# Attention with scores seven steps ahead in place of eight, the maxima's rows sent from ScalarE's queue, and chunk 3's sum behind a maxima split

**Trace summary.** The page is one execution under the profiler, slowest core; times in us unless marked ns, Lnnn a source line. Parts: engine busy times, 40 slices in busy tenths (PEclk is TensorE's granted clock), DMA queues, the critical chain, the costliest instruction groups (busy, mean ns, idle before and its releaser), DMA issues. The chain is left out here.

```text
span 467.2 us, 12474 instructions
## 1 busy us (share of the span) xinstructions
PE 408.2 (87%) x4812; PEld 306.2 (66%) x4812; DVE 263.4 (56%) x1038; ACT 213.5 (46%) x473; POOL 168.3 (36%) x239
## 2 busy tenths in 40 slices
PE   0898499999898786988888989879989998999996
PEld 0846499999547234545556666546785558999966
DVE  6462145555378675776766868224764444555535
ACT  1232045555332345665675877855513424555440
POOL 4127313333442573474256111105520751333330
PEclk9999689999999988998899999999998999999999
DMA  9998582000295142023003100000000114000025
GB/s 253 165 286 283 139 249 66 22 31 23 69 237 152 41 122 65 4 64 91 3 4 106 51 6 4 5 2 1 0 1 1 47 48 123 28 25 24 25 62 148
DMA packets 43146, 35.94 MB, mean 77 GB/s; under 512 B 4784, under 2 KB 37680, under 8 KB 42992
## 3 DMA queue, kind: packets, MB, share of 16 engines
q1 hardware_dynamic: 40368, 29.68, 25.2%
q0 software_dynamic: 2432, 5.00, 3.3%
q10 hardware_dynamic: 288, 0.47, 0.3%
HBM read 17.60 MB, written 11.05 MB: 61 GB/s over the span
## 5 line engine op out<-in xcount | busy, mean ns | idle before, releaser
L1195 DVE CUSTOM_DVE_ANT_0 att_shared_sg<-att_scores,masks 128x188 bf16<-128x188 f32 (+1 forms) x256 | 73.9, 345 | 28.9 <-PE att_scores L1335 26.1
L636 PE MATMUL m_bank<-m_xsT,m_expert_up 128*128 128x128 f32 x704 | 88.1, 281 | 0.0
L636 PEld LDWEIGHTS m_bank<-m_xsT,m_expert_up 128*128 128x128 f32 x704 | 84.7, 197 | 0.0
L1076 ACT ACTIVATE att_shared_aT<-att_turned 128x512 f32<-128x512 f32 (+1 forms) x128 | 67.8, 583 | 28.7 <-PE att_turned L1370 28.2
L171 POOL DMA_INDIRECT m_results<-expert_results,row_of_slot x44 | 42.2, 959 | 80.7 <-ACT expert_results L382 77.9
L530 DVE TENSOR_TENSOR m_aT<-m_bank,m_sg 128x512 f32<-128x512 f32 x44 | 30.4, 691 | 63.4 <-ACT m_sg L393 63.4
L646 PE MATMUL m_bank<-m_expert_down,m_aT 128*128 128x128 f32 x352 | 46.7, 276 | 1.0 <-DVE m_aT L530 1.0
L329 POOL DMA_INDIRECT m_sorted_rows<-h_rows,m_put_at x32 | 31.1, 972 | 37.3 <-DVE m_put_at L483 28.2
L1387 PE MATMUL att_out<-att_shared_aT,att_v_ones 128*16 128x128 f32 x992 | 41.0, 283 | 3.6 <-issue 1.8
L646 PEld LDWEIGHTS m_bank<-m_expert_down,m_aT 128*128 128x128 f32 x352 | 42.8, 192 | 1.4 <-DVE m_aT L530 1.4
L363 ACT ACTIVATE m_xsT<-m_bank 128x128 f32<-128x128 f32 x44 | 12.2, 277 | 67.7 <-PE m_bank L625 67.7
(11 more groups left out here) (187 smaller groups left out, 692.3 us busy)
## 6 DMA issues: line engine op xcount, KB each, us to landing
att_q_stack<-att_split SPq DMA_DIRECT2D x24, 128.0 KB
att_k_stack<-att_split SPq DMA_DIRECT2D x24, 128.0 KB, 2.5
m_sorted_rows<-m_xs SPq DMA_DIRECT2D x2, 1419.0 KB, 17.1
m_xs<-m_sorted_rows SPq DMA_DIRECT2D x4, 516.0 KB, 5.8
m_results<-zeros SPq DMA_DIRECT2D x2, 1024.0 KB, 8.9
z_rows<-m_results SPq DMA_DIRECT2D x8, 256.0 KB, 3.8
Wg<-L_ffn_Wg SPq DMA_DIRECT2D x1, 1792.0 KB, 21.6
Wu<-L_ffn_Wu SPq DMA_DIRECT2D x1, 1792.0 KB, 18.7
```

The costliest lines, as they stand in the source:

```text
L636: last = pe.matmul(bank_of[i % 2][:, P * c:P * c + P], wup[:, i % 2, k, P * c:P * c + P], xsT[:, i % 2, :], start=True, stop=True)
L1076: act.activation(dst, src, ACT.Exp).then_inc(s_exp, 1)
L1195: dve.tensor_tensor_reduce(junk[:, n % 4, keys], pS[bank % 3][:, i, keys], table, 1.0, -3e38, ALU.add, ALU.max, mx[:, t % 4, col:col + 1]) ...
```

**Old kernel.**

- time before, median of 3 runs: 470.67 us (469.68 to 471.04)
- profiled execution, its own time: 468.96 us
- its span, first to last instruction: 467.2 us
- mean granted TensorE clock: 0.963 of full speed
- busy, TensorE / VectorE / ScalarE / GpSimd: 408.2 / 263.4 / 213.5 / 168.3 us
- ScalarE's exponentials (L1076), 128: 67.8 us
- VectorE's maxima (L1195), 256: 73.9 us
- TensorE's turned product (L1370), 992: 22.3 us

**Computes.**

```python
x = x + 0.5 * ffn_ref(layernorm(x))      # experts: router, top-1 of 7, plus a shared one
x = x + attn_ref(layernorm(x))           # a whole block, below
x = x + 0.5 * ffn_ref(layernorm(x))

def _block(x, ...):                       # 16 heads of 8, window of 125 rows
    h = _layernorm(x, norm1_w, norm1_b)
    Q, K, V = proj(wq), proj(wk), proj(wv)
    Q = Q * cos + _rotate_half(Q) * sin
    K = K * cos + _rotate_half(K) * sin
    mask = where((diff >= 0) & (diff < WINDOW), 0.0, -inf)
    attn = softmax(einsum('bhtd,bhsd->bhts', Q, K) / scale + mask)
    x = x + einsum('btd,ed->bte', einsum('bhts,bhsd->bhtd', attn, V), wo) * ls1
    f = gelu(layernorm(x, norm2_w, norm2_b) @ w1.T + b1) @ w2.T + b2
    return x + f * ls2
```

**Patch.** The lag goes from 16 to 14 units. With it the turning of the maxima goes from unit 10.5 to 9.6 of a tile, their split from 9 (ahead of all else at that unit) to 8.5, and the product for the values from 14 to 12. The two transfers of the maxima's rows are issued by ScalarE, right behind its copy, instead of SyncE. GpSimd's sum of chunk 3 goes from -16.1 to -14.5, behind the split of tile 5's maxima, and VectorE's first two statistics of that chunk from -13 to -12.

```diff
-LAG = 16
+LAG = 14
...
-MAX_AT, V_AT = 10.5, 14.0
+MAX_AT, V_AT = 9.6, 12.0
...
-COMB_AT = (None, -16, -13.1, -16.1)
-STAT_AT = (None, (-15.5, -15.5, -15.5, -15.5), (-11, -11, -9, -9), (-13, -13, -9, -9))
+COMB_AT = (None, -16, -13.1, -14.5)
+STAT_AT = (None, (-15.5, -15.5, -15.5, -15.5), (-11, -11, -9, -9), (-12, -12, -9, -9))
...
-        ev.append((k + 9, 0, ("max_split", t)))
+        ev.append((k + 8.5, 3, ("max_split", t)))
...
         def _(sp):
-            def max_rows(t):
-                c, j = divmod(t, CH)
-                sp.wait_ge(s_free, job[("max_turn", t)] + 1)
-                for r in range(2):
-                    sp.dma_start(qs[ROWS * r:ROWS * r + ROWS, c % 2, :, P * j:P * j + P][MAX_ROWS],
-                                 mrows[3 * HJ * r:3 * HJ * r + 3 * HJ, t % 2, :]).then_inc(s_mr[t % 2], 16)
...
-            walk(timeline, {"stack": stack, "max_rows": max_rows, "rotary": load_rotary})
+            walk(timeline, {"stack": stack, "rotary": load_rotary})
...
         def _(act):
+            def max_rows(t):
+                c, j = divmod(t, CH)
+                act.wait_ge(s_free, job[("max_turn", t)] + 1)
+                for r in range(2):
+                    act.dma_start(qs[ROWS * r:ROWS * r + ROWS, c % 2, :, P * j:P * j + P][MAX_ROWS],
+                                  mrows[3 * HJ * r:3 * HJ * r + 3 * HJ, t % 2, :]).then_inc(s_mr[t % 2], 16)
...
-            walk(main, {"turn": turn, "v": v, "max_turn": max_turn, "out": out, "turned": turned,
+            walk(main, {"turn": turn, "v": v, "max_turn": max_turn, "max_rows": max_rows, "out": out, "turned": turned,
                         "turn2": turn2, "drain": drain, "zrow": zrow, "h2": h2})
```

**Forecast.** The prediction took TensorE to set the attention stage's time, with ScalarE's slack used up by the issue. It summed 470.7 + 7.0 of stalls - 3.6 of gain = 474.1 us and predicted 473.8 us, range 466.5 to 480.0.

**Outcome.** The edit cost 5.4% of the run time.

The change makes the kernel slower: 495.50 us (495.24 to 495.83, 4 runs) against 470.86 us (469.68 to 471.45, 4 runs), ratio 1.0537, 95% interval 1.0502 to 1.0572. The profiled execution has a span of 493.7 us (before: 467.2) and a mean granted TensorE clock of 0.941 (before: 0.963). All of it lies in the attention stage: the first matmul of the stage behind it starts at 340.57 us in place of 313.43, 27.1 us later.

The account below looks back on a forecast made before the run.

Parts of the forecast that it names:

- ScalarE's slack is gone: Attention stage: ScalarE's 5.7 us of work plus 1.7 us of issue, 7.4 us, exceeds the tile's 7.31 us.
- TensorE stalls 0.7 us in each of ten tiles: Attention tiles without projections: TensorE, only about a step ahead, stalls about 0.7 us each, 7 us in all.
- the prediction's own sum, 7.4 against 7.31 us: ScalarE in one attention tile: 5.7 us of use plus 1.7 us to issue two transfers, against the tile's 7.31 us.
- TensorE meets GpSimd before the split is done: Turn of the maxima in attention: moved about 1.8 us earlier, it comes before GpSimd's split is done; only 0.6 us counted.
- the forecast's gain of 3.6 us: Attention stage: about 0.6 us around the split, plus no more than about 3 us for tile 1 and the filling step.
- one step of 1.8 us: Attention stage: the transpose of the split maxima moves one step earlier, 7.31 / 4, about 1.8 us.
- one filling step less: Attention stage: one filling step with filler matmuls of 1.46 us is removed; with tile 1, no more than about 3 us.
- no wait for tile 1's rows: Tile 1's rows no longer queue behind stack transfers on SyncE, ending TensorE's 3.1 us wait for them.
- chunk 3's sum out of the way: Chunk 3's sum no longer runs ahead of a split, where the wait was 2.4 us; only 0.6 us counted there.
- The strongest other way, the banks absorb the issue: Attention stage: stalls shrink to about 2 us, both waits go nearly whole, 5.5 us, ending at 467.2 us; chance of faster 0.31.

**Why the prediction was wrong.**

The direction was right (slower), the size was not: 473.8 us was forecast (its sum came to 474.1), at most 480.0, and 495.5 was measured.

**The main cause.** TensorE works in order and now meets the turn of the maxima before GpSimd has split them. It stands there 15.0 us in place of 3.5, and runs on a lower granted clock after each of the long waits. From tile 2's turn to tile 10's the kernel takes 95.3 us in place of 78.4, 16.9 us more; 9.5 of them are idle time of TensorE and 7.4 are the same matmuls running slower. With the rows put back on SyncE this stretch does not change (95.3 us). With GpSimd's work on queries and keys put behind the maxima's split as well, it falls to 83.8 us and the kernel from 485.0 to 478.2 us. The turn moved alone, at the old lag, costs 8.1 us. But the early turn is not the whole of it: put back to its old place at the new lag, it made the kernel slower still (515.7 us in place of 495.5; with the rows on SyncE 487.4 in place of 485.0). It then waits for the split only 0.7 us (4.0 with the rows on SyncE), but 10.6 us (9.5) for the bank that it shares with the output of an earlier tile, a job that the new lag has put right ahead of it. So the cause is the early turn and the new lag together: neither of the two places tried is free at this lag.

**The second cause.** The issue of two transfers blocks ScalarE for 1.5 us in each tile: 495.5 against 485.0 us with the rows on SyncE, 10.5 us; as the only change to the kernel before, 6.9 us.

The prediction's steps, one by one:

1. *ScalarE's slack is gone, TensorE stalls 0.7 us in each of ten tiles, 7 us in all.* The effect was right and the size near: a tile without projections went from 7.31 to 8.10 us, and the whole came to 10.5 us here and 6.9 us alone. The reason given was not right. ScalarE computes 5.42 us in such a tile (5.7 was a share of a longer stretch), and the issue took 1.49 to 1.52 us in all tiles but the first (1.69 was SyncE's first pair; others there took 1.44 to 1.55). That makes 6.9 us, so the slack is not used up. The issue costs because it stands in one piece ahead of exponentials that TensorE needs: in such a tile TensorE waits 0.59 us for a bank, where it had no such wait, and 0.43 in place of 0.30 us for the copy of the values' product. Even by the prediction's own sum, 7.4 against 7.31 us, a stall of 0.7 us does not follow, so that its size came near was partly luck. The place was only half right: in tiles 2 to 10 the queue costs nothing in the sum (47.62 us with the rows from ScalarE and 47.56 from SyncE for tiles 2 to 6, 47.71 and 47.72 for 6 to 10). What was left out is the end of the stage, 3.6 us, where the granted clock was 0.81 in place of 1.00.

2. *TensorE meets GpSimd before the split is done; I count only 0.6 us there.* This is the step that failed. The meeting was foreseen, but priced at one tile only: the 0.6 us stand in the forecast's gain of 3.6 us, as what is left of tile 5's wait of 2.4 us after 1.8 us for the earlier turn, and no other tile is in the sum. Measured were 15.0 us of such waits in seven tiles in place of 3.5 us in two, 11.5 us more, and the lower clock behind them. The prediction took the move as one step of 1.8 us. At tile 4 the way from the chunk's second projection to the turn was 191.57 to 200.65 us before, 9.08 us, and is 5.69 us after: 3.4 us less. The jump passes a step that holds another projection (1.1 us), and with the lag at 14 and the values' product at 12 other jobs of the bank come ahead of the projection instead of behind it. The chain from that projection through VectorE's rotary product, GpSimd's four parts and the maxima's split is 7.9 us in both kernels. So a slack of 1.2 us became a shortfall of 2.2. Tiles 4, 5, 8 and 9 wait in this way, 1.0 to 2.8 us each. In tiles 1 and 2 (2.1 and 3.1 us) other work stands ahead of the split on GpSimd as well: the keys of chunk 1, and the norm of chunk 2, for whose variances GpSimd had first waited 5.4 us for VectorE.

3. *The clock* was not in the sum at all, and it made 7.4 of the 16.9 us lost in tiles 2 to 10. From 219 to 228 us, where TensorE ends a wait of 2.76 us at tile 5, the mean granted clock was 0.62, so mostly the lower of its two levels of 1.2 and 2.4 GHz; right behind the wait eight score matmuls took 0.53 us in place of 0.36. The Trainium skill, page "TensorE: Matmul & The Clock Gate", section "Part 1: The HAM clock gate", says that the clock is throttled by default and that activity releases it; the trace agrees, with 0.99 from 186 to 205 us, before tile 4's wait of 2.36 us ends, and 0.69 from 205 to 210.

4. *A gain of 3.6 us: one filling step less, no wait for tile 1's rows, chunk 3's sum out of the way.* None of it is left in the time. The filling step did go (27 filler matmuls in place of 30), but its price of 1.46 us was one at the lower clock, behind a wait of 1.08 us at tile 0 (granted clock 0.66 from 163 to 168 us); the filling steps that stay take 0.82 us at most. Tile 1's rows no longer make TensorE wait. But a wait of 2.1 us for tile 1's split and one of 3.1 us for tile 2's stand in their place, and tile 2's turn comes at 183.02 us in place of 180.79. Chunk 3's sum does run behind tile 5's split now, yet that wait is 2.76 us, where it was 2.38: what holds the split up is now GpSimd's work on the keys ahead of it.

5. *The strongest other way, the banks absorb the issue*, didn't happen: TensorE waits 5.2 us for exponentials to free a bank of turned scores, where it had no such wait before.

What stays open: with the rows on SyncE and the four long waits gone, the kernel still took 478.2 us, 8 us more than before. The trace shows 4.7 us of waits for splits of tiles 1 and 2, 3.4 us in the shared bank behind the copy of the values' product, 2.9 us for rows and 2.2 us for VectorE's maxima, but how much the shorter lag would cost or give with the bank's jobs laid out for it was not tried. Nor was the clock tried by itself, with TensorE kept busy through the waits.

**What to carry to other kernels.**

On an engine that works in order, moving one job a step earlier is priced by the longest chain that ends at that job, followed back over all engines: how much slack it has, and what else the job jumps over. Look at every tile of a period, as the tiles with extra work on the supplier (here GpSimd's splits of queries and keys) decide. When jobs share a bank or a queue, a new lag shifts all of them against each other, and a place that was good at the old lag can be a collision at the new one; and a transfer sent from a compute engine takes that engine's own time in each period, in one piece. Idle time of the engine as long as the issue does not make it free: here ScalarE computed 5.42 of a tile's 7.31 us, and 1.5 us of issue still made the tile 0.8 us longer, because work that TensorE needed next stood behind it.

**What the runs showed of the hardware.**

- Each of TensorE's five waits of 2.1 to 3.1 us for the split was followed by matmuls at the lower clock; the mean granted around or behind them was 0.53 from 168.8 to 177.5 us, 0.51 from 183 to 186, 0.69 from 205 to 210, 0.62 from 219 to 228 and 0.50 from 268.8 to 275. Of shorter waits this holds for some only: behind one of 0.96 us at tile 8 it was 0.59 (254 to 258 us), while with only the turn moved in the kernel before it stayed at 1.00 behind one of 1.49 us at tile 4 (203 to 208 us). Of the 16.9 us lost in tiles 2 to 10, 7.4 were matmuls running slower.
- ScalarE's queue took 0.73 us to issue one transfer of 6 KB (24 rows of 256 B), SyncE's 0.70 (medians of 32), and ScalarE computed nothing in that time: between a copy that ends at 304.96 us and an exponential at 306.58 stand only the two issues, 1.49 us. The Trainium skill, page "DMA: Bandwidth & Descriptors", section "Issuing engines are not separate DMA queues", says that starting transfers on several engines saves only the time to initiate them, and calls that time usually small relative to the transfer itself. Against a tile it was not small here: two such issues are 1.5 of 7.3 us, and taking them from SyncE to ScalarE put that time where it counted (6.9 us as the only change).
